# Two convolution layers on eight images: another order for the second image's statistics loads, and a part of the first image's splits on GpSimd

### Which function is being tuned?

```python
def _gn(v, G=4, eps=1e-5):
    B_, C_, H_, W_ = v.shape
    g = v.reshape(B_, G, C_ // G, H_, W_)
    m = jnp.mean(g, axis=(2, 3, 4), keepdims=True)
    s = jnp.var(g, axis=(2, 3, 4), keepdims=True)
    return ((g - m) / jnp.sqrt(s + eps)).reshape(v.shape)

x = x + _L0_conv_ref(_gn(x), L0_conv_weight, L0_conv_bias)
x = x + _L1_conv_ref(_gn(x), L1_conv_weight, L1_conv_bias)
```

### What was edited?

Image 1's chunks come two at a time in steps 28 to 41 in place of steps 0 to 13, so steps 0 to 27 and 42 to 49 have one each. They use eight slots in place of four, the last eight of `y_cache`, with the eight semaphores of image 0's chunks. And for image 0's layer 0, the lower half of 36 groups is made by GpSimd: every odd group from 5 to 27, and from 29 on each that 3 does not divide. For these ScalarE, right after the upper half, also scales the group in place in float32, and GpSimd subtracts the upper half from it.

```diff
@@ schedule
-        for _ in range(2 if t < CHUNKS - T + 14 else 1):
+        for _ in range(2 if seam <= t < seam + CHUNKS - T + 14 else 1):
             put(chunks, t, (1, index))
@@ conv_preact_program
+    held_by.update({(0, CACHED - FIRST_RING + c % FIRST_RING): (1, c) for c in range(CHUNKS)})
...
+    shared = [g for g in range(4, T + 1) if (g % 2 if g <= SEAM else g % 3)]
@@ chunk_place
-            if image == 0:
+            if image <= 1:
                 s = index % FIRST_RING
-                return y_cache[:, s, :, :], first_loaded[s], 16 * (index // FIRST_RING + 1)
+                i = s if image == 0 else CACHED - FIRST_RING + s
+                turn = (CHUNKS * image + index) // FIRST_RING
+                return y_cache[:, cache_slot(0, i), :, :], first_loaded[s], 16 * (turn + 1)
@@ load_chunk
-                if image == 0:
-                    if index >= FIRST_RING:
-                        sp.wait_ge(chunk_done, index - FIRST_RING + 1)
+                if image <= 1:
+                    if image == 1 or index >= FIRST_RING:
+                        sp.wait_ge(chunk_done, CHUNKS * image + index - FIRST_RING + 1)
@@ split_high (ScalarE)
+                    if (l, b) == (0, 0) and g in shared:
+
+                        nc.scalar.activation(source(0, 0, g), source(0, 0, g), ACT.Identity,
+                                             scale=factor[:, 0, 0:1]).then_inc(scaled, 1)
@@ split_low (VectorE)
+                    if (l, b) == (0, 0) and g in shared:
+                        continue
@@ GpSimd
+            def split_low(k):
+
+                for g in new_groups(k):
+                    if g in shared:
+                        pool.wait_ge(scaled, shared.index(g) + 1)
+                        nc.gpsimd.tensor_tensor(half_of(0, 0, g, 1), source(0, 0, g), half_of(0, 0, g, 0),
+                                                ALU.subtract).then_inc(low_shared, 1)
...
             for n, k in enumerate(tasks):
                 store(n, k)
...
                 if n + LOOK + 1 < len(tasks) and tasks[n + LOOK + 1].layer == 0:
                     pad(tasks[n + LOOK + 1])
+                if n + LOOK < T:
+                    split_low(tasks[n + LOOK])
```

More of the change, by code:

```diff
@@ L162, in chunk_places @@
     def chunk_places(image, n):
-        if image == 1:
-            return CACHED - RING
         pair = (n - number[Task(1, image - 2, T - 1)]) // 2
@@ L175, in conv_preact_program @@
         for c in chunks_at[n]:
-            i = chunk_places(c[0], n)
+            i = chunk_places(c[0], n) if c[0] > 1 else None
             if i is not None:
@@ L181, in conv_preact_program @@
     held_by = {(c[0] - 1, i): c for c, (_, i) in chunk_spot.items()}
+    held_by.update({(0, CACHED - FIRST_RING + c % FIRST_RING): (1, c) for c in range(CHUNKS)})
     loads = []
     for n in range(-LOOK, len(tasks)):
-        loads += [Load("chunk", *c) for c in chunks_at.get(n, ()) if c not in chunk_spot]
+        loads += [Load("chunk", *c) for c in chunks_at.get(n, ()) if c not in chunk_spot and c[0] > 1]
         for m in splits.get(n, ()):
@@ L284, in conv_preact_program @@
         low_done = [sem(f"low_done{l}") for l in range(2)]
+        scaled = sem("scaled")
+        low_shared = sem("low_shared")
         sided = sem("sided")
@@ L325, in chunk_place, with lower_half @@
             return loaded_into(k), loaded[load_at[k] % INS], 16 * transfers(k)
+        def lower_half(layer, image, g):
+            at = place(layer, image, g)
+            if layer:
+                return low_done[1], at + 1
+            if image == 0 and g in shared:
+                return low_shared, shared.index(g) + 1
+            return low_done[0], at + 1 - sum(i <= at for i in shared)
         def source(layer, image, g):
@@ L366, in load @@
                         l = "xy".index(before.kind)
-                        sp.wait_ge(low_done[l], place(l, before.image, before.index) + 1)
+                        sp.wait_ge(*lower_half(l, before.image, before.index))
                 to, signal = loaded_into(k), loaded[i % INS]
@@ L394, in _ @@
                 for c in chunks_at.get(n + 1, ()):
-                    if c in chunk_spot:
+                    if c in chunk_spot or c[0] == 1:
                         load_chunk(*c)
@@ L529, in convolve @@
                         if g in new and part == 2:
-                            pe.wait_ge(low_done[l], place(l, b, g) + 1)
+                            pe.wait_ge(*lower_half(l, b, g))
                         for dn in range(2):
```

### What did one profiled run look like?

The page is one execution under the profiler, slowest core; times in us unless marked ns, Lnnn a source line. Parts: engine busy times, 40 slices in busy tenths (PEclk is TensorE's granted clock), DMA queues, the critical chain, the costliest instruction groups (busy, mean ns, idle before and its releaser), DMA issues.

```text
span 2995.2 us, 112821 instructions
## 1 busy us (share of the span) xinstructions
PE 2753.5 (92%) x50080; PEld 1666.3 (56%) x50080; DVE 2669.9 (89%) x3640; ACT 2314.3 (77%) x2098; POOL 915.0 (31%) x2332
## 2 busy tenths in 40 slices
PE   0477899999999999999999999999999999999999
PEld 0233455556555565555655565555755457566799
DVE  8999999998999989998999989999899988777744
ACT  0356678887887887877888788888888788888887
POOL 0111233324332333223332243323433233322344
PEclk9999999999999999999999999999999999999999
DMA  9899599999999999999999999999999999868759
GB/s 393 337 411 337 201 348 406 354 386 342 403 384 373 367 349 415 362 384 350 381 412 356 396 341 396 391 364 367 353 412 370 377 355 333 298 209 302 290 217 363
DMA packets 292183, 1061.85 MB, mean 355 GB/s; under 512 B 33136, under 2 KB 33392, under 8 KB 291696
## 3 DMA queue, kind: packets, MB, share of 16 engines
q1 hardware_dynamic: 183296, 663.31, 60.7%
q0 software_dynamic: 107392, 390.64, 32.3%
q10 hardware_dynamic: 1008, 0.69, 0.1%
HBM read 663.92 MB, written 390.59 MB: 352 GB/s over the span
## 4 chain that ended last, share of the span: by engine, by line
DVE 34%; PE 30%; DMA 27%; ACT 5%; issue 2%; POOL 2%; SPq 0%; ACTq 0%; DVEq 0%
PE conv L535 29%; DMA ins<-x 24%; DVE split L774 14%; DVE x_moments L609 10%; DVE y_moments L786 7%; ACT split L429 3%; DMA y<-outs 2%; POOL ins L828 1%; DMA ins<-y 1%; ACT outs L462 1%; DMA y_cache<-x_rows 1%; ACT y_cache L462 1%; DVE mv_y L630 0%; SPq L355 0%; DVE mv_x L624 0%
## 5 line engine op out<-in xcount | busy, mean ns | idle before, releaser
L535 PE MATMUL conv<-split,w_high 64*64 64x512 f16 x32768 | 2225.9, 379 | 109.7 <-ACT outs L462 60.8
L535 PEld LDWEIGHTS conv<-split,w_high 64*64 64x64 f16 x32768 | 1094.8, 107 | 832.8 <-ACT outs L462 90.2
L535 PE MATMUL conv<-split,w_low 64*64 64x512 f16 x16384 | 1297.1, 378 | 0.0
L429 ACT ACTIVATE split<-ins,factor 128x1026 f16<-128x1026 f32 (+1 forms) x752 | 859.4, 1144 | 415.0 <-POOL ins L828 354.5
L774 DVE SCALAR_TENSOR_TENSOR split<-ins,factor,split 128x1026 f16<-128x1026 f32 (+1 forms) x752 | 959.8, 1279 | 222.4 <-ACT split L429 209.8
L462 ACT ACTIVATE outs<-conv,shift,undo 128x1024 f32<-128x1024 f32 x728 | 873.0, 1199 | 167.1 <-PE conv L535 143.1
L535 PEld LDWEIGHTS conv<-split,w_low 64*64 64x64 f16 x16384 | 563.0, 107 | 345.2 <-issue 6.2
L609 DVE BATCH_NORM_STATS2 x_moments<-y_cache 128x6 f32<-128x512 f32 x952 | 602.4, 678 | 8.0 <-DMA y_cache<-x_rows 7.6
L863 POOL DMA_DIRECT2D out<-outs x512 | 289.0, 564 | 429.9 <-ACT outs L462 407.2
L774 DVE SCALAR_TENSOR_TENSOR split<-y_cache,factor,split 128x1024 f16<-128x1024 f32 x288 | 365.8, 1273 | 43.3 <-ACT split L429 43.2
L462 ACT ACTIVATE y_cache<-conv,shift,undo 128x1024 f32<-128x1024 f32 x288 | 344.7, 1197 | 69.8 <-PE conv L535 68.3
(11 more groups left out here) (70 smaller groups left out, 310.6 us busy)
## 6 DMA issues: line engine op xcount, KB each, us to landing
ins<-x SPq DMA_DIRECT2D x520, 513.0 KB, 7.5
out<-outs POOLq DMA_DIRECT2D x512, 512.0 KB, 7.1
y_cache<-x_rows SPq DMA_DIRECT2D x476, 512.0 KB, 8.6
y<-outs POOLq DMA_DIRECT2D x224, 512.0 KB, 7.8
ins<-y SPq DMA_DIRECT2D x224, 512.0 KB, 6.7
ins<-x_rows SPq DMA_DIRECT2D x36, 512.0 KB, 7.1
y_end<-y_cache POOLq DMA_DIRECT2D x8, 512.0 KB, 6.7
ins<-y_end SPq DMA_DIRECT2D x8, 256.0 KB, 5.6
```

Of the source, the lines that this page charges most:

```text
L429: nc.scalar.activation(half_of(l, b, g, 0), source(l, b, g), ACT.Identity, scale=factor[:, l, b % 2:b % 2 + 1]).then_inc(high_done[l], 1)
L535: last = pe.matmul(conv[lane * HALF:(lane + 1) * HALF, n % 2, h, :], weights[l][ks, b % 2, of, dg, dn, :], split[ks, slot, half, lane, dn: ...
```

### How fast was the old version?

| | |
|---|---|
| median of three runs | 2998.62 us |
| profiled execution | 2997.22 us |
| its span | 2995.2 us |
| PE (TensorE) busy | 2753.5 us, 92% |
| DVE (VectorE) busy | 2669.9 us, 89% |
| ACT (ScalarE) busy | 2314.3 us, 77% |
| POOL (GpSimd) busy | 915.0 us, 31% |
| traffic with HBM over the span | 352 GB/s |

### Did it help?

Run time went down by 0.51%.

| | before | after |
|---|---|---|
| median | 2998.17 us (7 runs, 2991.34 to 3002.07) | 2979.4 us (7 runs, 2976.88 to 2986.57) |
| ratio, 95% interval | | 0.9949 [0.9938, 0.996] |
| span of the profiled execution | 2995.2 us | 2977.4 us |

The kernel is faster by 0.4 to 0.6%. That is about 15 us by the ratio; the two medians are 18.8 us apart. To see where, I took from both traces the time at which ScalarE begins to bring step n's result from PSUM. It is one instruction for each step, on one engine, so its starts show the pace of the stretch. The last step of image 0's layer 0 is 63.

The account below looks back on a forecast made before the run. The prediction took DMA engines to bound image 0's layer 0 up to step 28 and VectorE from there. Its terms, 18 - 6 - 3 + 4 - 2 = 11 us gained, gave 2988 us, between 2977 and 3004.

Parts of the forecast that it names:

- Steps 0 to 28: Image 0's layer 0, DMA engines full: moving 14 chunks, 7.3 MB, out at 415 GB/s gives 18 us.
- Steps 28 to 42: Where the moved chunks land: VectorE pays 1.19 us more, is spared 0.8, about 4.0 us a step; 6 us come back.
- collisions and the longer way: 3 us added for VectorE's lower halves held up by GpSimd's reads and the longer way through ScalarE and GpSimd.
- Steps 42 to 50: VectorE falls to 2.8 us a step, ScalarE takes 3.1 and becomes the bound: 4 us gained.
- The last 14 steps: End of image 0's layer 0, held near 3 us by PE and the statistics chain: ScalarE's 3.1 costs 2 us.
- The subtraction on GpSimd: 1026 elements estimated at about 3.5 us from 511 in 1.7, fitting two steps in three at 4 us.
- the way to a slower kernel: GpSimd takes 5 us or more, bounds steps 42 to 64 at 3.8 us, x's buffers freed late: about 3006 us.
- The sum: Over image 0's layer 0: 18 - 6 - 3 + 4 - 2 = 11 us gained.

### Why was the prediction right, and where not?

**The main cause.** About 11 of the 15 us come from GpSimd and ScalarE taking the lower halves from VectorE in the steps where VectorE is the bound. With that part alone (the chunks' loads in their old order, in four buffers) the kernel took 2984.95 us, ratio 0.9964, and steps 28 to 50 shrank from 74.3 to 65.0 us. Moving 14 chunk loads later, with eight buffers, adds 4.5 us by the ratios and 5.9 us by the start of step 63. That is the difference of two large numbers: it takes 19.8 us from the first 14 steps (72.4 to 52.6) and puts 13.8 into steps 28 to 42 (41.5 to 55.3). Alone, with every lower half on VectorE, the move brought nothing, 2994.26 us, ratio 1.0 [0.9988, 1.0012], since there the price in VectorE's time is 16.4 us. And it needs the eight buffers: with four in place of eight the full change took 2994.9 us, ratio 0.9993.

**Steps 0 to 28: 18 us less, for 14 chunks fewer at 415 GB/s.** Right: 18.2 us less in the first 14 steps and nothing in the next 14. That VectorE does not bound them is shown by putting the twelve odd groups' lower halves back on it: 106.2 us against 106.4. What is left is the traffic, at 416 to 417 GB/s in the windows of the full change.

**Steps 28 to 42: 4.0 us a step by VectorE, 6 us lost, and 3 more for collisions and the longer way.** The pace after was right (3.96) and so was the total (9.6 us), but the total by luck, as its parts were not. The 14 steps before the change took 45.8 us, 3.27 each, not the 3.57 that the chain of VectorE shows later on: the first of them came 2.1 to 3.8 us apart (231.81, 235.56, 239.31, 241.87, 245.44, 247.57). So the stretch before was put 4.2 us too long by 3.57 a step, and the 3 us added for collisions happened to make up for most of that. No collision shows in this stretch of the trace after: VectorE's lower halves last 1.27 us as before.

**Steps 42 to 50: ScalarE's 3.1 us in place of 3.57, 4 us gained.** Measured 4.5 us, at 3.0 us a step. ScalarE alone would be faster (2.82 us, as below); the chain of waits here also runs over VectorE until 273 us and then over a load of x of 5.73 us.

**The last 14 steps: held near 3 us by TensorE and the chain of statistics, so ScalarE's 3.1 costs 2 us.** This step failed, and in its sign: 2.5 us were gained. It had the wrong bound for the kernel before. Its steps 50 to 63 took 47.8 us, 3.67 each, and VectorE was the bound, with less than 0.5 us of idle time from 306 to 354 us. These are rows of its chain of waits (L774 is the lower half, L624 gathers the next image's x statistics):

```profile
317.45 1.19 DVE split L774
318.63 1.81 DVE mv_x L624 x2
321.58 1.19 DVE split L774
322.77 1.20 DVE y_moments L786 x2
323.97 1.19 DVE split L774
```

So taking lower halves from VectorE paid here too. It also had ScalarE's cost wrong, which was added up from durations (1.15 + 1.2 + two thirds of 1.15 = 3.1). Its successive instructions start 1.04 to 1.09 us apart, so a step costs 2.82 us. I had made just this correction for VectorE, whose 1.27 us count 1.19 in the chain, and not for ScalarE. The starts of the results split the stretch in two. From step 50 to 59 the full change took 25.4 us against 32.0 before, 6.6 less. From step 59 to 63 it took 19.9 against 15.8, 4.1 more, as TensorE waited 7.39 us for the next image's scales where it had waited 2.7.

**The subtraction on GpSimd, estimated at 3.5 us** from a one-tensor operation on 511 elements (1.73 us): measured 2.04 us. The forecast sum did not use it, and the way to a slower kernel would have needed 5 us. The Trainium skill, in "GPSIMD Engine Reference", section 3.1, gives 4497 ns for 2048 float32 elements of `tensor_tensor`; in proportion that is an estimate of 2.25 us for 1026, and the trace's 2.04 us lies near it.

**The sum.** 11 us less were forecast. Measured were 15 by the ratio and 16 at step 63. The term that was mis-sized is the last stretch, by 4.5 us: 2 us lost were forecast and 2.5 gained.

### What carries over to other kernels?

Moving work from one stretch to another is worth only what the receiving stretch has free, on the engine that bounds it there: here 7.3 MB left a full DMA system for 18 us and came back as VectorE's work for 16, and only with VectorE relieved in that same stretch was a part of it kept. Cost an engine that works without gaps by the distance between starts, not by durations. And when one in-order queue issues two kinds of loads, a ring too small for one kind holds up the other: look for the wait at the queue, not only at the engine that reads the ring, and follow the chain of waits through it.

### What did the runs show of the hardware?

GpSimd's subtraction holds up VectorE's instructions that read two tensors from SBUF. In the timeline of VectorE after, in the chain that computes the next image's scales, these rows stand (the first is the same operation undisturbed):

```profile
314.89 0.16 DVE L689 SCALAR_TENSOR_TENSOR tmp<-guess 128x4 f32<-128x4 f32 x1
315.09 0.16 DVE L690 TENSOR_TENSOR tmp<-tmp,var_eps 128x4 f32<-128x4 f32 x1
315.29 1.85 DVE L691 SCALAR_TENSOR_TENSOR guess<-tmp,guess 128x4 f32<-128x4 f32 x1
317.17 1.29 DVE L811 BATCH_NORM_STATS2 y_moments<-y_cache 128x6 f32<-128x512 f32 x2
318.38 2.06 DVE L700 TENSOR_TENSOR table<-table,guess 128x4 f32<-128x4 f32 x1
```

and in GpSimd's timeline of the same execution:

```profile
315.12 2.00 POOL L866 TENSOR_TENSOR split<-ins,split 128x1026 f16<-128x1026 f32 x1 [1.73 <-ACT ins L452]
...
318.29 2.13 POOL L866 TENSOR_TENSOR split<-ins,split 128x1026 f16<-128x1026 f32 x1 [1.02 <-ACT ins L452]
```

Instructions on four elements that take 0.16 us took 1.85 and 2.06, and ended at 317.14 and 320.44, within 0.02 us of the ends of the two subtractions (317.12, 320.42). Statistics, with one input, were not held up: two that began at 307.68 and 310.85, while subtractions ran (306.64 to 308.78 and 309.81 to 311.81), took their usual 1.29. In the kernel with four buffers a lower half begun at 266.96 against a subtraction that ended at 267.69 took 1.82 us in place of 1.27. This agrees with the Trainium skill, "SBUF — State Buffer", section "SBUF: two separate sides", by which the port pair that VectorE and GpSimd share is held for a whole instruction and the other fully waits, for VectorE's operations with two SBUF inputs against a GpSimd operation that reads SBUF. Here the two hold-ups cost the chain about 3.6 us. TensorE then waited once for 7.39 us for the chain's result (2.7 before); how much of that wait they made was not tried.

In steps 28 to 42 the same collisions would have been possible and did not show, with all five lower halves of VectorE from 213 to 275 us at 1.27 us. There its only two-input work is one instruction in three steps; that this is why none was hit is likely and was not tried.
